# Cross-attention scores made twice, by query for the maximum and by key for the exponential, on two row halves of the array

### What does this kernel compute?

```python
def attention(x_norm, ctx, tau, delta):                 # Wq ... bo are 256x256 weights and biases
    q, k, v = heads(x_norm @ Wq.T + bq), heads(ctx @ Wk.T + bk), heads(ctx @ Wv.T + bv)
    scores = einsum('bhqd,bhkd->bhqk', q, k)
    scores = (scores * tau[:, :, None, None] + delta[:, None, None, :]) / sqrt(16)
    p = softmax(scores, axis=-1)                        # over the 77 keys
    return merge(einsum('bhqk,bhkd->bhqd', p, v)) @ Wo.T + bo

x = x + attention(layernorm(x), ctx, tau, fside)
# then a mixture of experts on layernorm(x): softmax gate, the two best of 8 experts, gelu, weighted sum
x = x + experts(layernorm(x), gate_w, fc_w, proj_w)
```

### What does the change do?

Scores are made twice. For the maximum, a unit is 128 queries x 8 heads: the upper and the lower 64 rows of the array each make four heads' scores, with one matmul each, in two PSUM banks, and VectorE only reduces them. The negated maxima of four units are split in two bf16 parts and transposed by TensorE in four transposes, which ScalarE copies to SBUF. For the exponential, the scores are made again with keys on the partitions (77 x 512 queries for each of two heads, one on each row half), a bf16 product with a selection matrix adds the maximum, and ScalarE takes the exponential of both heads from PSUM, with the key's bias, straight to where the product with the values reads it. Gone are the pass that adds the maximum, the transposes of the probabilities and their copies. The masked keys and values of both batches are kept. The loop over the middle blocks is unrolled on four engines, the queries of the next block are projected at other places, and in the expert stage the weight offsets of the last tiles are loaded ahead. The diff is cut to its core (blank lines are left out).

```diff
-        SCORE, PROBT, OUTB, SUMB, SIDE = [0, 1], [4, 5], 6, 7, [2, 3]
+        KEYS, MAXB, OUTB, SUMB, SIDE = [0, 1], [4, 5], 6, 7, [2, 3]
...
-        head_mask = sb("head_mask", [P, 2, 4])
+        head_mask = sb("head_mask", [P, RT, HR])
+        row_mask = sb("row_mask", [P, HR])
+        ident_bf = sb("ident_bf", [P, P], BF16)
+        pick = sb("pick", [P, HR, KV], BF16)
...
-        kbd = sb("kbd", [P, KD, 2, 4, KV])
-        vpad = sb("vpad", [KV, H, 2 * DK])
+        kz = sb("kz", [P, KD, B, HR, KV])
+        vpad = sb("vpad", [KV, B, H, 2 * DK])
-        dparts = sb("dparts", [3, B, KV], BF16)
-        tau_cur = sb("tau_cur", [P, 1])
-        bq_cur = sb("bq_cur", [P, KD])
+        dparts = sb("dparts", [P, B, KV], BF16)
+        d_col = sb("d_col", [KV, 2, B])
+        tau_q = sb("tau_q", [P, B])
+        bq_q = sb("bq_q", [P, B, KD])
-        probs = sb("probs", [P, 4, 4, KV])
-        nmax = sb("nmax", [P, 2, 4])
+        top = sb("top", [P, T, RT, HR])
+        top_bf = sb("top_bf", [P, T, RT, HALF], BF16)
+        topT = sb("topT", [P, BLK], BF16)
...
-        probsT = arena[0:KV, :].rearrange("p (s j n) -> p s j n", s=2, j=4)
+        probsT = arena[0:KV, :].rearrange("p (s a r n) -> p s a r n", s=2, a=2, r=RT)
+        topT_ps = ps[:, MAXB[0], 0:BLK // 2].bitcast(BF16)
...
+        def max_unit(k, u):
+            s = u // 2
+            n = PAIRS * k + HR + 1 + s
+            return n // PAIRS, n % PAIRS // T, n % T
...
+            sp.wait_ge(d_split, 1)
+            for r in range(RT):
+                for i in range(3):
+                    sp.dma_start(dparts[HALF * r + i:HALF * r + i + 1, :, :].rearrange("p b k -> p (b k)"),
+                                 d_bf3[:, i * B * KV:(i + 1) * B * KV]).then_inc(d_moved, 16)
...
-                                    pattern=[[-DK, 2], [-2 * DK, 4]], channel_multiplier=1))
+                                    pattern=[[-HALF, RT], [-DK, HR]], channel_multiplier=1))
-                                    pattern=[[DK, 2], [2 * DK, 4]], channel_multiplier=-1))
+                                    pattern=[[HALF, RT], [DK, HR]], channel_multiplier=-1))
+            link(pool.tensor_tensor(row_mask[:], head_mask[:, 0, :], head_mask[:, 1, :], ALU.add))
+            link(pool.tensor_copy(ident_bf[:], ident[:]))
+            link(pool.memset(top_bf[:], 0.0))
+            link(pool.memset(pick[:], 0.0))
+            for r in range(RT):
+                for part in range(2):
+                    link(pool.affine_select(out=pick[:], in_=pick[:], compare_op=ALU.not_equal, fill=1.0, base=-(HALF * r + HR * part),
+                                            pattern=[[-1, HR], [0, KV]], channel_multiplier=1))
...
-                wait(pool, scores_made, U * HALVES * b - (0 if m or not b else U // 2))
-                pool.tensor_tensor(kbd[:, m].rearrange("p a j k -> p (a j) k"),
-                                   kT[:, m, b:b + 1, :].to_broadcast([P, 8, KV]),
-                                   head_mask[:].rearrange("p a (j o) -> p (a j) o", o=1).to_broadcast([P, 8, KV]), ALU.mult).then_inc(keys_ready, 1)
+                pool.tensor_tensor(kz[:, m, b], kT[:, m, b:b + 1, :].to_broadcast([P, HR, KV]),
+                                   row_mask[:].rearrange("p (i o) -> p i o", o=1).to_broadcast([P, HR, KV]), ALU.mult).then_inc(keys_ready, 1)
-                wait(pool, pv_made, NG * HALVES * b)
-                    last = pool.tensor_copy(vpad[:, par::2, par * DK:(par + 1) * DK],
+                    last = pool.tensor_copy(vpad[:, b, par::2, par * DK:(par + 1) * DK],
...
-                    if c == POOL_PLAN["keys"] and (k + 1) % HALVES == 0 and k + 1 < NBLK:
-                        batch_keys((k + 1) // HALVES, 0)
+                    if c == POOL_PLAN["second_batch"] and k == 0:
+                        for m in range(KD):
+                            batch_keys(1, m)
+                        batch_values(1)
...
                 last.then_inc(setup_pe, 1)
             pe.wait_ge(consts_ready, 2)
-            def project_queries(m, n):
+            def project_queries(k, m, n, bank):
                 pe.wait_ge(xT_copied, KD * n)
+                if k:
+                    pe.wait_ge(maxes_read, PAIRS * k + T * m)
                 for c in range(KD):
-                    last = pe.matmul(ps[:, SIDE[m], :], wqT[:, c, m * P:(m + 1) * P], xnT[:, 0, c, :], start=(c == 0), stop=(c == KD - 1))
+                    last = pe.matmul(ps[:, bank, :], wqT[:, c, m * P:(m + 1) * P], xnT[:, 0, c, :], start=(c == 0), stop=(c == KD - 1))
                 last.then_inc(q_made, 1)
-            def scores(k, u):
-                g, t = divmod(u, T)
-                m, par = divmod(g, 2)
-                if u % (U // 2) == 0:
+            def row_tile(r):
+                return slice(HALF * r, HALF * (r + 1))
+            def maxes(k, m, t):
+                b = k // HALVES
+                if t == 0:
                     pe.wait_ge(q_ready, KD * k + m + 1)
-                    pe.wait_ge(keys_ready, KD * (k // HALVES) + m + 1)
-                wait(pe, shifted, U * k + u - 1)
-                o = ps[:, SCORE[u % 2], 0:4 * KV]
-                pe.matmul(o, qT[:, m, t * P:(t + 1) * P], kbd[:, m, par].rearrange("p j k -> p (j k)"), start=True, stop=False)
-                pe.matmul(o, ones_bf[0:3, :], dparts[:, bass.ds(k // HALVES, 1), :].to_broadcast([3, 4, KV]), start=False, stop=True).then_inc(scores_made, 1)
-            def transpose_probs(k, u):
-                pe.wait_ge(probs_ready, U * k + u + 1)
-                wait(pe, pT_copied, U * k + u - 1)
-                for j in range(4):
-                    last = pe.transpose(ps[0:KV, PROBT[u % 2], j * P:(j + 1) * P], probs[:, u % 4, j, :], ident[:])
-                last.then_inc(pT_made, 1)
+                    pe.wait_ge(keys_ready, KD * b + m + 1)
+                    wait(pe, topT_copied, KD * k + m)
+                wait(pe, maxes_read, PAIRS * k + T * m + t)
+                for r in range(RT):
+                    pe.matmul(ps[:, MAXB[r], 0:HR * KV], qT[row_tile(r), m, t * P:(t + 1) * P],
+                              kz[row_tile(r), m, b].rearrange("p i k -> p (i k)"), start=True, stop=False)
+                for r in range(RT):
+                    last = pe.matmul(ps[:, MAXB[r], 0:HR * KV], ones_bf[row_tile(r), :],
+                                     dparts[row_tile(r), b:b + 1, :].to_broadcast([HALF, HR, KV]), start=False, stop=True)
+                last.then_inc(maxes_made, 1)
+            def turn_maxes(k, m):
+                pe.wait_ge(top_split, KD * k + m + 1)
+                for t in range(T):
+                    last = pe.transpose(topT_ps[:, t * P:(t + 1) * P], top_bf[:, t].rearrange("p r c -> p (r c)"), ident_bf[:])
+                last.then_inc(topT_made, 1)
+            def key_scores(k, s):
+                m, i, b = s // HR, 2 * (s % 2) + s % HR // 2, k // HALVES
+                wait(pe, probs_ready, PAIRS * k + s)
+                for r in range(RT):
+                    pe.matmul(ps[0:KV, KEYS[r], :], kz[row_tile(r), m, b, i, :], qT[row_tile(r), m, :], start=True, stop=False)
+                if s % HR == 0:
+                    pe.wait_ge(topT_copied, KD * k + m + 1)
+                for r in range(RT):
+                    last = pe.matmul(ps[0:KV, KEYS[r], :], pick[row_tile(r), i, :], topT[row_tile(r), :], start=False, stop=True)
+                last.then_inc(scores_made, 1)
             def weigh_values(k, g, parts=(0, 1)):
                 m, par = divmod(g, 2)
                 if 0 in parts:
-                    pe.wait_ge(pT_copied, U * k + T * (g + 1))
+                    pe.wait_ge(probs_ready, PAIRS * k + 2 * (g + 1))
                     if g == 0:
                         pe.wait_ge(values_ready, k // HALVES + 1)
                     if par == 0:
...
-                                         ones_pad[:, par, :] if part else vpad[:, 8 * m + 2 * j + par, :],
-                                         probsT[:, g % 2, j, :], start=(par == 0), stop=(par == 1))
+                                         ones_pad[:, par, :] if part else vpad[:, k // HALVES, 8 * m + 2 * j + par, :],
+                                         probsT[:, g % 2, j % 2, j // 2, :], start=(par == 0), stop=(par == 1))
...
                 plan = PE_PLAN[kind(post, pre)]
                 n_first, n_second = (2 * k + 1 if post else 2), (2 * k + 2 if pre else 2 * k + 1)
-                if not post:
-                    pe.wait_ge(d_moved, 48)
-                    pe.wait_ge(setup_dve, B)
-                    scores(k, 0)
-                    scores(k, 1)
                 for u in range(U):
-                    if u + 2 < U:
-                        scores(k, u + 2)
-                    elif pre:
-                        scores(k + 1, u + 2 - U)
-                    if u >= 1:
-                        transpose_probs(k, u - 1)
-                    elif post:
-                        transpose_probs(k - 1, U - 1)
```

(208 more changed lines are left out.)

14 lines of the change are left out of this document (6 added, 8 removed).

### Where does the old version spend its time?

One profiled execution on the slowest core, in us unless ns is written; L12 is line 12 of the kernel. 1 busy time (PEld: TensorE's weight loads), 2 busy tenths in 40 slices (PEclk: granted clock), 3 DMA queues, 4 the chain that ended last, 5 costly groups with the idle time before them and its releaser, 6 DMA issues.

```text
span 477.0 us, 10315 instructions
## 1 busy us (share of the span) xinstructions
PE 417.3 (87%) x3118; PEld 299.1 (63%) x3119; DVE 300.9 (63%) x858; ACT 207.9 (44%) x404; POOL 186.9 (39%) x177
## 2 busy tenths in 40 slices
PE   2789998987999879885998999999999999998870
PEld 2545445443455344424886788889898988876760
DVE  5183789898879778977579655555555555443430
ACT  2538986687469957841532222222222322121110
POOL 3403643546835684464017523222222222332121
PEclk9988997997599989956899999999999999999996
DMA  8312361436243534424109723233223232331211
GB/s 239 109 36 84 116 223 43 134 104 226 83 140 110 176 132 118 133 84 129 27 24 234 131 40 55 45 50 48 45 44 44 44 46 46 48 56 24 25 15 19
DMA packets 37445, 42.08 MB, mean 88 GB/s; under 512 B 4027, under 2 KB 32291, under 8 KB 37411
## 3 DMA queue, kind: packets, MB, share of 16 engines
q1 hardware_dynamic: 30175, 32.30, 23.3%
q0 software_dynamic: 7152, 9.34, 12.7%
q10 hardware_dynamic: 84, 0.00, 0.0%
HBM read 27.55 MB, written 14.08 MB: 87 GB/s over the span
## 4 chain that ended last, share of the span: by engine, by line
PE 63%; DVE 16%; ACT 7%; issue 6%; DMA 3%; POOL 2%; ACTq 1%; SPq 1%; DVEq 0%; POOLq 0%
PE ps L806 21%; PE ps L819 15%; PE ps L632 5%; PE ps L640 5%; PE ps L832 3%; PE ps L655 3%; PE ps L665 2%; PE ps L633 2%; PE ps L594 2%; DVE nmax L1105 1%; POOL lists L500 1%; ACT w_stage L954 1%; DVE rows L1087 1%; PE ps L783 1%; DVE probs L1108 1%
## 5 line engine op out<-in xcount | busy, mean ns | idle before, releaser
L806 PE MATMUL ps<-arena,fcw 128*128 128x256 f16 (+1 forms) x1104 | 122.9, 259 | 9.4 <-issue 7.3
L1015 ACT ACTIVATE arena<-ps 128x512 f32<-128x512 f32 x78 | 46.6, 597 | 169.2 <-PE ps L806 162.1
L806 PEld LDWEIGHTS ps<-arena,fcw 128*128 x1104 | 97.5, 98 | 26.4 <-issue 13.6
L1348 DVE CAST arena<-arena 128x512 f16<-128x512 f32 x78 | 33.3, 427 | 101.8 <-ACT arena L1015 101.5
L819 PE MATMUL ps<-prw,arena 128*128 x768 | 94.3, 273 | 2.3 <-DVE arena L1350 2.2
L819 PEld LDWEIGHTS ps<-prw,arena 128*128 128x128 f16 x768 | 75.0, 98 | 11.2 <-issue 2.8
L558 POOL DMA_INDIRECT out<-x_in,y_row x20 | 31.8, 1589 | 91.2 <-DVE x_in L1355 84.8
L632 PE MATMUL ps<-kbd,qT 128*128 128x308 f32 x128 | 52.7, 497 | 16.4 <-DVE probs L1108 13.7
L558 POOL DMA_INDIRECT out<-probs,y_row x19 | 29.7, 1561 | 76.6 <-DVE probs L1355 71.2
L486 POOL TENSOR_TENSOR fcw<-w_stage,fcw 128x512 f16<-128x512 f32 x32 | 36.7, 1160 | 50.0 <-ACT w_stage L954 49.8
L1350 DVE TENSOR_TENSOR arena<-arena 128x512 f16<-128x512 f32 x78 | 54.1, 693 | 2.7
(11 more groups left out here) (173 smaller groups left out, 475.3 us busy)
## 6 DMA issues: line engine op xcount, KB each, us to landing
w_stage<-in_L_ffn_fc_w SPq DMA_DIRECT2D x32, 256.0 KB, 3.4
w_stage<-in_L_ffn_proj_w SPq DMA_DIRECT2D x32, 256.0 KB, 2.8
lists<-x SPq DMA_DIRECT2D x9, 258.0 KB, 5.3
qT<-lists SPq DMA_DIRECT2D x8, 258.0 KB, 2.8
xnT<-lists SPq DMA_DIRECT2D x8, 258.0 KB, 2.7
x_in<-in_x SPq DMA_DIRECT2D x4, 512.0 KB, 3.8
x<-in_x SPq DMA_DIRECT2D x4, 512.0 KB, 5.3
out<-x SPq DMA_DIRECT2D x4, 512.0 KB, 3.2
```

Source lines behind the costliest of these rows:

```text
L806: last = pe.matmul(o, fcw[:, bass.ds(w + ((2 * k + wp) * F + f * P), P)], xT16[:, s, xp, k * rows:(k + 1) * rows], start=(n == 0), stop=(n ...
L1015: act.activation(h32[:, step % 2, :], ps[:, HID[step % 2], :], ACT.Gelu, scale=1.0 / W_SCALE).then_inc(gelu_ready, 1)
```

### How long did it take before?

| | us |
|---|---|
| median time | 475.19 (473.28 to 476.35) |
| profiled execution: its own time / its span | 478.88 / 477.0 |
| TensorE matmul busy | 417.3 (87%) |
| VectorE busy | 300.9 (63%) |
| ScalarE busy | 207.9 (44%) |
| GpSimd busy | 186.9 (39%) |
| chain that ended last: TensorE, VectorE, ScalarE, issue | 63%, 16%, 7%, 6% |
| mean granted TensorE clock | 0.93 of full speed |

### What was expected?

TensorE was taken to mostly bound the attention stage. From 475 us, less 19 (work), 8 (waits) and 3 (offsets), plus 5 (first maxima), came 450, taken as 452 us, 8 in 10 between 436 and 474.

### Faster or slower?

The kernel now needs 2.0% more time.

The changed kernel takes 486.99 us (median of four, 481.01 to 489.01), the kernel before in the same runs 475.77. The ratio is 1.0197, with a 95% interval of 1.0140 to 1.0254: 2% slower. The forecast was 452 us, between 436 and 474, so it failed, and in the direction.

The account below looks back on a forecast made before the run.

Parts of the forecast that it names:

- The row halves of the array run together: Attention-stage scores: both row halves at once, 0.43 us per pass of 512 columns; shown for column quarters, by no row for halves.
- The strongest way to slower: Attention stage: row halves one after another, scores 11.4 us more a block, about 502 us; slower by over 1% had 0.14.
- the 3 us of the offsets: Last expert tiles: weight offsets loaded ahead give perhaps 3 us.
- TensorE's work falls by 19 us: Attention stage, four blocks: TensorE's work goes from 21.6 to 16.8 us a block, 4.8 less each, 19 in all.
- TensorE's waits fall by 8 us: Attention stage: ScalarE and VectorE have less to do, so TensorE waits 2 us less a block, 8 in all.
- more idle time may lower the clock: TensorE: more idle may lower its clock; named as a point against the change, without a size.
- The 5 us for the first maxima before any key scores: Attention stage: first maxima go back and forth between TensorE and VectorE before any key scores, costing about 5 us.

### Why was the prediction wrong: TensorE's work shrank as forecast, and VectorE, held up by GpSimd, kept TensorE waiting?

The main cause: the change put VectorE's small SBUF operations, and the one it added, next to GpSimd's subtractions of the expert weights. While GpSimd read SBUF these operations stood still: one negation of 0.18 us took 7.32. TensorE, whose list runs in order, had less work of its own to cover the wait. Its idle time in the attention stage rose from 16.3 to 52.9 us, more than its work fell (19.6 us). With the small operands moved to PSUM and GpSimd's work untouched, the changed kernel took 464.62 us instead of 486.99, and the kernel before took 475.84 beside it. That turns the loss into a gain, but not into the forecast one: about half of the added idle time remains without the hold, as said below.

Point by point:

- The row halves of the array run together: right. Two products of 512 columns, four passes, took 1.02 us where one after another they would take 1.7; the forecast had 0.86 for them. The strongest way to slower that was named, halves one after another at about 502 us, did not occur. (Its terms as written, 475 + 46 - 16, make 505; 502 needs the 3 us of the offsets as well.)
- TensorE's work falls by 19 us: right. In the attention stage its busy time went from 169.35 to 149.71 us, 19.6 less. That the number fits so closely is in part luck: the granted clock fell from 0.89 to 0.86, which stretches the work. In the two kernels without the subtractions, at 0.93 and 0.94, the difference is 24.8.
- TensorE's waits fall by 8 us because ScalarE and VectorE have less to do: this is the step that failed. They rose by 36.6 us. The step took lighter engines for earlier results. VectorE was less busy (149.88 to 139.87 us in the stage), yet its results came later, at the places where TensorE's list needed them.
- Which operations were late: the negation of the maxima, 128 x 32 elements, took 13.8 us for eight, up to 7.32 us for one, where an undisturbed one takes 0.18. It is on the path from the maxima to the key scores. Five of the twelve chained operations of the second layer norm took 1.06 to 1.09 us each beside a subtraction in one block, against 0.16 or 0.17 without, and TensorE waited 6.45 us for those rows. In the kernel before, that chain met GpSimd idle.
- That VectorE was held at SBUF, and GpSimd was not just late: with the maxima alone in PSUM the kernel took 478.34 us, with the norms' operands there too 464.62, GpSimd doing the same work. With memsets of about the same total time in place of the subtractions it took 457.93. A share of lateness is likely to stay: TensorE's 14.6 us of waiting for the rows of the second norm only fell to 11.9 with the operands moved and to 11.5 with memsets, and to 4.6 when GpSimd had the time of the subtractions free.
- How much of the loss it is: with the subtractions left out the changed kernel gained 31.9 us (to 455.11) and the kernel before 8.3 (to 467.49). The difference, 23.6 us, is what they cost the changed kernel more than the old one.
- What remains without them is a smaller gain than forecast. TensorE then works 24.8 us less in the attention stage than in the old kernel treated alike (137.93 against 162.75), and idles 19.8 us more (33.9 against 14.1). Most of the saved work becomes waiting. The waits for the maxima are as long as those for the shifted scores were (11.0 against 11.3 us); added are mostly those for the rows of the norms (5.8), ScalarE's exponentials (5.0) and its copies for the gate (4.6). The likely reason is that an in-order list with less in it reaches each wait sooner; no run changed the order by itself, so this stays open. Even without GpSimd's hold the forecast of 8 us fewer waits would have failed. That 455.11 lies near the forecast 452 is luck: against the old kernel treated alike the gain is 12.4 us, and not 23.
- The clock: the granted TensorE clock in the attention stage was 0.89 before, 0.86 after and 0.94 in the changed kernel without the subtractions. With them, TensorE's work in the stage took 149.71 us, without 137.93, so the lower clock adds to the loss; that more idle time may lower the clock was named in the prediction, without a size.
- The offsets loaded ahead in the last expert tiles were put at 3 us: mis-sized. The expert stage is 7.7 us shorter (250.14 to 242.44), and with the old loading alone put back it was 250.02 again, in one run, with six gaps of about 1 us, 5.2 in all.
- The 5 us for the first maxima before any key scores: the waits are there, the added cost is smaller. From the first products for the maxima (21.48 us) to the first for the key scores (32.90) TensorE waits five times, 5.0 us in all. The kernel before has waits of 2.3 us in that stretch too, so about 3 are added.

The Trainium skill, page "SBUF — State Buffer", section "Who interferes with whom", says that a VectorE instruction with two SBUF inputs contends with a GpSimd instruction that reads SBUF but not with one that only writes it, and that tensor_scalar can take the shared pair of ports too. This case's traces agree: the two-input operation on 128 x 4 averaged 323 ns in the changed kernel, 172 ns with memsets of the same total time in place of the subtractions, and 170 ns with one input moved to PSUM. The negation, a tensor_scalar, averaged 1731 ns, 276 and, with its input in PSUM, 191.

### What carries over to other kernels?

When a change takes work from the busiest engine, ask what stands on the chain of results that this engine's list waits for, and price those operations at what they take beside the neighbours they will have, not at what they take alone. Before adding a small VectorE operation on SBUF to a chain, look in the timeline at what GpSimd does at that moment. If it reads SBUF there, give the operation a PSUM operand, which here took a few lines and gave back 8.7 us. Then ask which wait comes next in that list: here the rows of the second norm, which took back a part.

### What did the runs show of the hardware?

- A VectorE operation that comes while GpSimd is busy can wait out a whole run of GpSimd operations: 7.32 us for 128 x 32 elements, through three subtractions, an addition of 2.33 us and one more subtraction, with gaps of under 0.1 us between them. In the norm, where each small operation was chained to the last, one got its turn after each subtraction. What decides between the two is not shown.
- Two matmuls of 64 rows and 512 columns in float32, on the two row halves and into two PSUM banks, take 1.02 us together.
- TensorE's granted clock was low where the changed kernel's TensorE idled most: in the 25 us from 215 it was busy 12.43 us at 0.70. But idle time summed over the stage does not give the clock: the kernel before idled 16.3 us at 0.89, the changed kernel with the operands in PSUM 39.4 us at 0.91, and without the subtractions 33.9 us at 0.94. These runs do not show what sets it.
